# First attention: the queries' way over DRAM as one load per term; the splits of WO moved to the second attention

## The diff under test

parked_q becomes (3, 128, 256): each of the three stores writes 128 rows of 512 bytes in order. The loads back were three, one per part of the query, whose DRAM side repeated 16 rows of 4 KB three, two and one times; now they are six, one per term, each of 16 rows by 8 groups of 512 bytes. TensorE waits for six loads. The first two pieces of WO are no longer split in the first attention, the next three no longer in the first feed-forward, the last three no longer behind the queries of the second attention: all eight are split between the context values and the new keys of the second attention.

```diff
-        parked = nc.dram_tensor("parked_q", (3, 2 * HD0, G0, S), BF16, kind="Internal").ap()
+        parked = nc.dram_tensor("parked_q", (3, P, S), BF16, kind="Internal").ap()
...
-                    sp.dma_start(parked[x].rearrange("r j n -> j r n"), qp[:, x, 1, :]).then_inc(p.loaded["parked"], 16)
+                    sp.dma_start(parked[x], qp[:, x, 1, :]).then_inc(p.loaded["parked"], 16)
                 load_weights(p, sp, "WKC")
                 sp.wait_ge(p.loaded["parked"], 3 * 16)
-                row = 0
-                for x in range(3):
-                    n = 2 * HD0 * sum(qx == x for qx, kx in TERMS0)
-                    src = parked[x]
-                    sp.dma_start(Qt[row:row + n, G0:2 * G0, :], bass.AP(src.tensor, src.offset, [[0, n // (2 * HD0)], [G0 * S, 2 * HD0], [1, G0 * S]])).then_inc(p.loaded["queries"], 16)
-                    row += n
+                for n, (x, _) in enumerate(TERMS0):
+                    rows = slice(2 * HD0 * n, 2 * HD0 * (n + 1))
+                    sp.dma_start(Qt[rows, G0:2 * G0, :], parked[x].rearrange("(g r) n -> r g n", g=G0)).then_inc(p.loaded["queries"], 16)
                 load_weights(p, sp, "WVC WK WV WQ")
...  first attention, GpSimd
                 split_weights(p, g, "WA")
-                split_weights(p, g, "WO", slice(0, 2))
...  first attention, TensorE
                     if s == HALF:
-                        pe.wait_ge(p.loaded["queries"], 48)
+                        pe.wait_ge(p.loaded["queries"], 16 * len(TERMS0))
...  first feed-forward, GpSimd
-                g.wait_ge(s_hqT, 1)
-                split_weights(p, g, "WO", slice(2, 5))
...  second attention, GpSimd
                     split_in_place(g, p.V[:, t, :, :]).then_inc(p.ctx_sems["vlo"], 1)
+                split_weights(p, g, "WO")
                 for cc in range(2):
                     g.wait_ge(s_kt, cc + 1)
                     split_in_place(g, p.KT[:, 2 * cc:2 * cc + 2, T1:T1 + S, :]).then_inc(s_ktlo, 1)
...
                 turn_queries(3)
-                split_weights(p, g, "WO", slice(5, 8))
                 split_weights(p, g, "WG")
```

## The computation

```python
x = x + _L0_xattn_ref(_layernorm(x), ctx, ctx, mask, w_q, w_k, w_v, w_o, b_o)
x = x + _L0_ffn_ref(_layernorm(x), w1, w2, w3)
x = x + _L1_xattn_ref(_layernorm(x), ctx, wq, wk, wv, wo, wk_ctx, wv_ctx, q_norm_w, k_norm_w)
x = x + _L1_ffn_ref(_layernorm(x), ...)

# first attention: B, S = 4, 256 (one batch row on a core); G, HG, HD = 8, 4, 8
q = (Q @ w_q.T).reshape(B, S, G, HG, HD)
k = (K @ w_k.T).reshape(B, S, G, HD)
scores = jnp.einsum('bnghd,bmgd->bnghm', q, k) / scale     # then mask, softmax, times v, @ w_o.T

# second attention, its last line (2048 x 256 weight)
return out @ wo
```

## Where the time went without the edit

| what | value |
|---|---|
| time, median of 2 runs | 210.32 us (209.91 to 210.72) |
| the profiled execution: time; span of its slowest core (core 3) | 210.18 us; 208.2 us |
| core 3: PE / DVE / ACT / POOL busy | 181.0 / 132.9 / 98.6 / 104.9 us |

### Its profile

How to read it: one execution, slowest core, us unless ns; L and a number is a source line. 1 busy time by engine, 2 the same in 40 slices (tenths; PEclk the granted TensorE clock), 3 DMA queues, 4 the chain that set the end, 5 groups by cost and what they waited for, 6 DMA issues and landing times. The chain is left out here.

```text
span 208.2 us, 4057 instructions; the slowest of 8 cores (200.8 to 208.2 us)
## 1 busy us (share of the span) xinstructions
PE 181.0 (87%) x1568; PEld 132.7 (64%) x1568; DVE 132.9 (64%) x311; ACT 98.6 (47%) x204; POOL 104.9 (50%) x137
## 2 busy tenths in 40 slices
PE   7799915999974997799999898999957999999994
PEld 2476702666544673369974486778844889888872
DVE  7767622588663749729976587765625761856663
ACT  2584940585633431443578555645544364322320
POOL 8939213988994340340289999999933000000000
PEclk9999995799998569889999999999999999999999
DMA  4599299899910000099991000000000000000000
GB/s 138 109 253 262 62 231 378 297 270 296 334 76 0 0 3 0 0 276 315 316 382 53 0 3 0 0 3 0 2 3 0 0 3 3 0 0 5 0 0 25
DMA packets 12291, 21.33 MB, mean 102 GB/s; under 512 B 1808, under 2 KB 8081, under 8 KB 12017
## 3 DMA queue, kind: packets, MB, share of 16 engines
q1 hardware_dynamic: 11043, 20.20, 31.4%
q10 hardware_dynamic: 942, 0.79, 1.3%
q0 software_dynamic: 288, 0.10, 0.6%
HBM read 20.85 MB, written 0.33 MB: 102 GB/s over the span
## 5 line engine op out<-in xcount | busy, mean ns | idle before, releaser
L506 DVE TENSOR_REDUCE NM<-pair 128x2 bf16<-128x512 f32 (+1 forms) x24 | 16.1, 688 | 13.4 <-PE pair L645 9.4
L1719 PE MATMUL d<-zm,WB 128*128 128x256 bf16 x168 | 19.3, 272 | 0.3 <-DVE zm L1595 0.3
L926 POOL TENSOR_TENSOR kv_room<-kv_room 128x512 bf16<-128x512 f32 x6 | 6.6, 1118 | 23.3 <-DVE kv_room L1207 9.2
L447 ACT ACTIVATE PT<-pair 128x512 f32<-128x512 f32 x24 | 12.8, 604 | 10.9 <-PE pair L669 10.7
L1719 PEld LDWEIGHTS d<-zm,WB 128*128 128x128 bf16 x168 | 16.3, 98 | 2.3 <-issue 0.5
L1135 ACT ACTIVATE E<-c,bias,rq 128x512 f32<-128x512 f32 x16 | 12.3, 774 | 4.9 <-DVE bias L1222 4.9
L926 POOL TENSOR_TENSOR WB<-WB 128x448 bf16<-128x448 f32 x16 | 14.3, 937 | 0.0
L1231 DVE TENSOR_TENSOR ropeT<-c,ropeT 128x512 bf16<-128x512 f32 x16 | 10.7, 685 | 5.6 <-ACT ropeT L1143 5.6
L1378 PE MATMUL c<-kv_room,ropeT 128*128 128x128 bf16 x192 | 12.9, 218 | 1.2 <-DVE ropeT L1231 1.2
L1143 ACT ACTIVATE ropeT<-c 128x512 bf16<-128x512 f32 x16 | 9.2, 599 | 9.4 <-PE c L1365 9.4
L1378 PEld LDWEIGHTS c<-kv_room,ropeT 128*128 128x128 bf16 x192 | 11.7, 96 | 2.8 <-DVE ropeT L1231 1.8
(11 more groups left out here) (296 smaller groups left out, 469.5 us busy)
## 6 DMA issues: line engine op xcount, KB each, us to landing
WB<-WB_in SPq DMA_DIRECT2D x1, 3584.0 KB, 17.1
WQ<-WQ_in SPq DMA_DIRECT2D x1, 2048.0 KB, 17.1
WO<-WO_in SPq DMA_DIRECT2D x1, 2048.0 KB, 17.1
WG<-WG_in SPq DMA_DIRECT2D x1, 1792.0 KB, 21.0
WDA<-WDA_in SPq DMA_DIRECT2D x1, 1792.0 KB, 23.4
raw<-w12T_in SPq DMA_DIRECT2D x1, 1408.0 KB, 9.4
WA<-WA_in SPq DMA_DIRECT2D x1, 1024.0 KB, 9.2
WD<-WD_in SPq DMA_DIRECT2D x1, 896.0 KB, 19.2
```

The lines of the kernel that those rows point to most:

```text
L447: act.activation(exps(g)[:, i, :], bank[i][:, :], ACT.Exp).then_inc(s_e, 1)
L506: v.tensor_reduce(out, src, AX.X, ALU.max, negate=True).then_inc(s_fa, 1)
L926: return g.tensor_tensor(half(words, 1), words_f32(words), half(words, 0), ALU.subtract)
L1719: mm = pe.matmul(lora(m, w), half(p.WB[:, w, t, m * P:(m + 1) * P, :], x), zm[:, y, w, t, :], start=(i == 0), stop=(i == 3 * ET1 - 1))
```

## On the chip

Run time went down by 2.4%.

The changed kernel took 206.57 us (median of 11 executions, 203.38 to 207.97) against 210.08 us for the kernel before (10 executions, 208.72 to 211.71). The ratio is 0.976, with a 95% interval of 0.970 to 0.982: faster, by 2.4%, though the interval leaves open whether by more than 2%. Executions in which one half of the chip ran at a lower clock are left out of every ratio here, which is why it is not the ratio of the two medians (of the changed kernel it uses five executions, 203.38 to 206.31 us); the profile of one experiment, the queries' way alone, was taken in such an execution, so only its waits, the ends of its first block and single cores at full clock are used.

A forecast was written before the change was run, and what follows sets the result against it. The prediction took GpSimd to end the first block and TensorE work to chain the later stages. From 210.3 us, -5 at the border, +0.3 in the second attention and a little for less uneven cores gave 204.8 us, range 201.5 to 208.5.

The forecast's parts named there:

- 5 us at the border: End of the first attention: the block ends near 60 us instead of 65, and later stages see that 5 us.
- 0.3 us lost in the second attention: Second attention: the new keys' low halves and the scores behind them slip by 0 to 1 us, taken as 0.3.
- 0.8 us for less uneven cores: Slowest core's total: a little gained, as cores with waits of 1.7 to 3.3 us already end at 200.8 to 201.3 us.
- The two WO splits at the end of GpSimd's work: End of the first attention: taking GpSimd's two WO splits away, which end at 64.56 us, gives 2.0 us outright.
- The queries' wait: First attention, step 4: queries in SBUF by 28 us, about 5.5 us off TensorE's idle 6.55 us.
- What that wait was worth: First attention: TensorE alone would gain 8 us, but the block ends with its last engine, GpSimd.
- TensorE's own gain: First attention: 8 us for TensorE alone, from 5.5 us less wait and some 2.5 us by the clock staying up.
- WQ landing 3 us earlier: First attention: with the queries' backlog gone, WQ lands about 3 us before 42.4 us, with GpSimd's 19.5 us chain behind it.
- The first feed-forward: Stage behind the border: no term of its own; later stages, a chain of TensorE work, see the border's 5 us.
- The second attention: Second attention: the eight splits take 8 to 10 us against GpSimd's gap of 9.19 us; slip 0 to 1 us.

## Looking back

### Why the prediction was right in its sum, and wrong in one term and silent on another

The forecast was 204.8 us against 210.3, a ratio of 0.974; the measured ratio is 0.976 (0.970 to 0.982) and the time 206.57 us. The main cause of the gain is that the first attention ends earlier, by 2.1 us on the average core: the border, where the first feed-forward starts, came at 60.87 instead of 62.96 us. GpSimd ended last there. It no longer has two splits of the weight WO, 2.0 us, behind everything else, and it starts its rounding passes 0.8 us earlier; of these 2.8 us 0.7 are lost again, since on six cores VectorE and TensorE now end after it. A further 0.9 us came in the first feed-forward. With all WO splits moved alone the kernel took 0.978 (0.969 to 0.987) of the time before, nearly all of the change's effect; with the queries' way alone it took 0.983 (0.975 to 0.992).

The forecast was put together as 5 us at the border, 0.3 us lost in the second attention, and by its sum 0.8 us for less uneven cores. In the two profiles the slowest core's span fell by 4.3 us, from 208.2 to 203.9 us: 2.1 us at the border, 0.9 us in the feed-forward, 0.3 us behind it, and 1.0 us because the slowest core stands nearer to the mean (203.9 us before, 200.6 us after). So the term of 5 us was more than twice too large, and the sum came out near the measured time by gains that it did not have: that is luck. The ratio stands for 5.0 us; the profiles show where 4.3 us of them lie.

**The two WO splits at the end of GpSimd's work: right.** The prediction gave 2.0 us for them. With the WO splits moved alone GpSimd still ended last on every core, and from its rounding passes to its last split it took 11.3 instead of 13.4 us.

**The queries' wait: right.** The prediction had the queries in SBUF by 28 us and 5.5 us taken off a wait of 6.55 us. TensorE went on at 27.8 us after 0.55 us, and the mean wait of the cores fell from 4.07 to 0.16 us. The reason given, that few DMA engines carried the old loads, fits the DMA share of 0.17 at 23 to 24 us, when they had just been issued: less than three of 16 engines. The other reason given, pieces of 512 bytes, falls: with six loads of 4 KB rows the wait stayed away too, at a ratio of 0.977. The Trainium skill ("DMA: Bandwidth & Descriptors", "Rules for kernel authors") says that a leading zero-stride broadcast of c copies confines a whole DMA to at most c engines. The first two of the old loads began with 3 and 2 such copies, and the share of 0.17 agrees. That the number of loads grew from three to six as well was not separated from it.

**What that wait was worth: the bound right, TensorE's own gain wrong.** The prediction said that TensorE alone would gain 8 us but that GpSimd ends the block. GpSimd did: with the queries' way alone the border moved 0.7 us. TensorE's 8 us did not come, as the wait came back as another one. On core 1 TensorE reached the turning (transposing) of the attended values of group 5 at 47 us and stood there for 6.46 us, because VectorE waits for rounding passes of the ternary weights that GpSimd runs only behind its eight splits of the weight WQ. In a kernel with the splits of the weight WA moved to the feed-forward, putting the rounding ahead of six of WQ's splits cut that wait to 0.49 us, brought the border 3.7 us earlier and the ratio from 0.995 to 0.975. The clock that the prediction saw spared (2.5 us in one step) was kept behind the queries and lost here: on core 1 the granted clock was 0.50 at 52 to 56 us, behind that new idle time.

**WQ landing 3 us earlier: the step that failed.** The prediction let the load of WQ, the fourth behind the queries, land 3 us earlier once they no longer held up the DMA, and moved the border with it. The split of WQ started at 40.3 us on average against 40.6. Only cores 2 and 5 got it at 36 us, and they ended at 194.8 and 194.7 us; the six others, at 40.8 to 42.4 us, set the time. The load next behind the queries did gain what was forecast for WQ: the split of the weight WVC started at 29.5 us on average against 32.7. The step took the low DMA share of one early window for that of the whole wait. The windows say otherwise; these are core 3 before, then core 1 after (stretch and length, busy us of PE, PEld, DVE, ACT and POOL, granted clock, DMA share, GB/s):

```profile
23.00:27.00 4.00, 3.97 (x42) 2.41 (x40) 2.90 (x5) 4.00 (x9) 1.90 (x1) 1.00 0.36 78
27.00:29.00 2.00, 0.02 (x4) 0.00 (x0) 0.47 (x1) 1.38 (x3) 0.00 (x0) 1.00 1.04 254
29.00:31.00 2.00, 0.00 (x0) 0.00 (x0) 0.00 (x0) 0.00 (x0) 0.00 (x0) 1.00 1.05 245
31.00:34.00 3.00, 0.43 (x2) 0.16 (x3) 0.00 (x0) 0.00 (x0) 0.00 (x0) 0.66 1.05 335
34.00:38.00 4.00, 4.00 (x15) 2.20 (x14) 1.33 (x2) 1.77 (x4) 3.31 (x4) 0.50 0.98 400
38.00:42.00 4.00, 4.00 (x39) 2.66 (x38) 3.02 (x7) 2.21 (x7) 3.15 (x6) 0.91 0.86 251
```

```profile
23.00:27.00 4.00, 3.97 (x44) 2.62 (x42) 2.72 (x6) 4.00 (x9) 1.90 (x1) 1.00 0.62 137
27.00:29.00 2.00, 1.45 (x19) 0.80 (x9) 1.24 (x2) 1.60 (x3) 0.00 (x0) 1.00 0.98 219
...
31.00:34.00 3.00, 3.00 (x32) 1.95 (x24) 2.52 (x6) 2.15 (x6) 3.00 (x4) 1.00 1.04 304
34.00:38.00 4.00, 4.00 (x47) 2.55 (x48) 3.46 (x8) 3.15 (x8) 3.09 (x6) 1.00 0.96 301
38.00:42.00 4.00, 4.00 (x50) 2.56 (x42) 3.49 (x7) 2.45 (x6) 0.38 (x1) 1.00 0.87 269
```

Before, the DMA was fully busy from 27 us on, while TensorE waited: it was already fetching the weights behind the queries, 4.6 MB from 27 to 42 us (GB/s times length, summed). After, the share is the same and the rate no higher, 4.2 MB on this core. The idle transfer time lay between 23 and 27 us only, 0.31 MB before against 0.55 MB after, and 0.24 MB is under 1 us at these rates. Holding back the 4.75 MB of loads behind WQ brought its split forward by only 0.8 us on average. With six loads of 4 KB rows WQ's split started at 38.0 us on average in the one profile, at a ratio no better (0.977), so an effect of the row size on WQ is not ruled out. What does go with WQ's landing is when a core's stores of the queries had landed: the loads back, issued right behind them, went out at 18.5 and 18.9 us on cores 2 and 5, and at 20.6 to 21.8 us on the others. Why the stores land at such different times was not tried.

**The first feed-forward: not in the sum.** The prediction let everything behind the border shift rigidly. The stage shrank from 19.99 to 19.10 us, and to 18.58 us with the WO splits moved alone. Before, TensorE idled 3.7 to 3.9 us at the border, and on core 2 the clock behind it was 0.50; with the splits moved and 1.9 us of idle time it was 1.00 and the stage took 18.1 us. All 16 cores, over five kernels, whose clock stayed at 1.00 throughout this stage took 18.1 us in it, and so did cores that had three WO splits in it. So the stage's length follows the clock, and the splits cost nothing there by themselves. Filling the idle time with matmuls in the kernel before gave a ratio of 0.994 (0.989 to 0.999), though in the profile, its slowest execution, the stage shrank only to 19.59 us, as the clock fell later instead. So the idle time at the border is shown as a cause of the lost clock, and what makes it fall later stays open. This unforecast 0.9 us makes up part of the 2.9 us that are missing at the border.

**The second attention: right.** The eight splits were put at 8 to 10 us against a gap of 9.19 us, for a slip of 0 to 1 us. They took 8.93 us, GpSimd still waited 1.06 us for the keys, and the opening of the stage, up to its first scores, was as long as before (19.3 against 19.4 us).

### What to carry to other kernels

Before a wait is priced, ask which engine ends the stage without it, and what that engine's chain hangs on: here 4 us of TensorE's wait were worth 0.7 us at the end of the block, and the 2 us of GpSimd's tail came off in full while GpSimd ended last. A load that repeats its source was quick here as one load per copy with its 16 rows outermost. Read the DMA share over the whole of a wait and not in one window of it: here the backlog of the queries held up the load next in the queue by 3 us, and the fourth by almost nothing, as the DMA was busy meanwhile. Work moved to where one engine is idle should not slow another that the stage hangs on: four splits moved into the first feed-forward made it 2.0 us longer.

### What the runs showed of the hardware

- Four GpSimd splits at the head of the feed-forward stretched VectorE's two float32 tensor_scalar instructions beside them (1.46 us against 0.74 us together, the second 1.13 us against 0.41 us), and the stage grew by 2.0 us. The Trainium skill ("SBUF — State Buffer", "SBUF: two separate sides") states that GpSimd and certain VectorE instructions take a shared pair of ports by an exclusive lock, the loser waiting for the whole instruction; these rows agree, and no run isolates it. Three WO splits beside other VectorE work later in that stage cost nothing: 18.09 us with and without them, at full clock.
- The first feed-forward took 18.1 us on every core whose clock stayed at 1.00 and up to 21.7 us where it was at 0.50 for some 8 us; the cores of one execution differed in this.
- In the kernel before, with 3.7 to 3.9 us of idle TensorE at the border, the granted clock was 0.50 within 4 us behind it on seven of eight cores; with 1.4 to 1.9 us of it, in the kernel with only the WO splits moved, on one.
- With all eight cores loading, a DMA share of about 1.0 went with anything from 245 to 400 GB/s on one core.
